# Macaron layer on one core: the attention's sums on GpSimd reordered, its gate product moved to VectorE, its exponentials moved up in ScalarE's order

**Trace summary.** How to read it: one execution, slowest core, us unless ns; L and a number is a source line. 1 busy time by engine, 2 the same in 40 slices (tenths; PEclk the granted TensorE clock), 3 DMA queues, 4 the chain that set the end, 5 groups by cost and what they waited for, 6 DMA issues and landing times.

```text
span 360.0 us, 5575 instructions
## 1 busy us (share of the span) xinstructions
PE 233.9 (65%) x1289; PEld 179.0 (50%) x1294; DVE 251.6 (70%) x860; ACT 182.7 (51%) x484; POOL 195.1 (54%) x203
## 2 busy tenths in 40 slices
PE   2881589999992673485385682645511399999940
PEld 0571448999981221143144361543510289999930
DVE  5888926666663589999999999889760066666620
ACT  1686129888862255136237653321300098888820
POOL 6220077776403778777764255445777116666670
PEclk9996559999998596666867887556555599999995
DMA  7999212433512111001100000001111551111100
GB/s 224 295 291 303 54 44 66 110 100 94 72 51 65 46 51 29 15 15 29 29 0 3 1 0 0 0 27 41 58 58 59 170 182 46 41 46 47 44 13 0
DMA packets 31174, 25.40 MB, mean 71 GB/s; under 512 B 3994, under 2 KB 27433, under 8 KB 31144
## 3 DMA queue, kind: packets, MB, share of 16 engines
q1 hardware_dynamic: 26600, 15.92, 15.2%
q0 software_dynamic: 4544, 9.12, 9.2%
HBM read 13.04 MB, written 12.44 MB: 71 GB/s over the span
## 4 chain that ended last, share of the span: by engine, by line
PE 39%; DVE 28%; POOL 12%; issue 12%; DMA 4%; ACT 2%; SPq 1%; POOLq 0%; DVEq 0%
PE y_ps L1286 10%; POOL slot_scratch L448 8%; PE up_ps L1263 5%; PE up_ps L1264 5%; PE up_ps L1265 5%; PE ht_ps L1275 5%; DVE down_raw L1141 4%; POOL x_xn L453 3%; DVE up_raw L1096 3%; PE tr L1254 3%; DVE rows_stats L716 2%; PE ht_ps L1179 2%; DVE rows_var L725 2%; DVE rows_mean L723 2%; DVE rows_mean L729 1%
## 5 line engine op out<-in xcount | busy, mean ns | idle before, releaser
L956 DVE TENSOR_TENSOR hid<-up_ps,silu 128x256 f32<-128x256 f32 x78 | 33.1, 425 | 35.3 <-ACT silu L579 35.3
L437 POOL DMA_INDIRECT gathered<-xn_scratch,src_tok x39 | 37.3, 956 | 34.5 <-DVE src_tok L938 21.6
L571 ACT ACTIVATE xt_hi<-tr,cols 128x128 fp32r<-128x128 f32 x78 | 28.5, 367 | 48.1 <-PE tr L1254 47.9
L461 POOL DMA_INDIRECT out<-rows_mem,x_xn x36 | 35.4, 983 | 30.6 <-DVE rows_mem L964 15.7
L1286 PEld LDWEIGHTS y_ps<-down_half,ht 128*128 128x128 f32 x312 | 46.2, 190 | 7.4 <-issue 1.2
L1286 PE MATMUL y_ps<-down_half,ht 128*128 x312 | 47.8, 275 | 0.2
L453 POOL DMA_INDIRECT x_xn<-y_scratch,pos_i x32 | 33.5, 1046 | 25.7 <-DMA y_scratch<-y_out 16.9
L947 DVE SCALAR_TENSOR_TENSOR xt_lo<-tr,cols,xt_hi 128x128 fp32r<-128x128 f32 x78 | 27.2, 350 | 28.4 <-ACT xt_hi L571 21.1
L448 POOL DMA_INDIRECT slot_scratch<-rows_mem,pos x32 | 30.8, 963 | 16.2 <-issue 13.5
L1263 PE MATMUL up_ps<-up_hi,xt_hi 128*128 x78 | 38.7, 496 | 0.2
L562 ACT ACTIVATE rows_log<-rows_arg 128x12 f32<-128x12 f32 x13 | 2.8, 213 | 67.8 <-DVE rows_arg L746 67.8
(11 more groups left out here) (221 smaller groups left out, 624.1 us busy)
## 6 DMA issues: line engine op xcount, KB each, us to landing
slot_scratch<-empty_row SPq DMA_DIRECT2D x1, 2808.0 KB, 13.4
x_xn<-slot_scratch SPq DMA_DIRECT2D x13, 216.0 KB, 4.2
y_scratch<-y_out SPq DMA_DIRECT2D x13, 192.0 KB, 2.1
x_xn<-in_L_attn_inputs SPq DMA_DIRECT2D x8, 256.0 KB, 4.0
up_raw<-in_L_ffn_up_w SPq DMA_DIRECT2D x1, 2048.0 KB, 9.5
xn_scratch<-x_xn SPq DMA_DIRECT2D x8, 256.0 KB, 3.7
gathered<-xn_scratch,src_tok POOLq DMA_INDIRECT x39, 2.5
out<-rows_mem,x_xn POOLq DMA_INDIRECT x36, 2.2
```

Of the source, the lines that this page charges most:

```text
L437: pool.indirect_dma_start(gathered[:, j % GATHER_BUFS, :], None, xn_dram, bass.IndirectOffsetOnAxis(ap=src_tok[:, j:j + 1], axis=0)).then_ ...
L461: pool.indirect_dma_start(out_rows, bass.IndirectOffsetOnAxis(ap=token, axis=0), out_buf(j), None, bounds_check=TOKENS - 1, oob_is_err=Fal ...
L956: v.tensor_tensor(hid[:, n % HID_BUFS, :], up_ps[n % 2][:, 0:HID], silu[:, n % 2, :], ALU.mult).then_inc(hid_ready, 1)
```

**Timings so far.**

| what | value |
|---|---|
| time, median of 3 runs | 363.86 us (361.95 to 364.65) |
| the profiled execution, its time and its span | 362.04 us, span 360.0 us |
| busy over the span: PE, DVE, ACT, POOL | 65%, 70%, 51%, 54% |
| busy from 155 to 215 us, DVE | 9.86 us or more of every 10 us |
| granted TensorE clock, 135 to 225 us, in slices of 10 us | 0.66 to 0.84 of full speed |
| start of the reciprocal in steps 2 to 9 | 138.68, 151.85, 164.59, 178.06, 191.37, 203.73, 216.09, 229.19 us |

**Computes.**

```
x = x + 0.5 * ffn(layernorm(x))
# attention
rkv = einsum('blh,hu->blu', layernorm(x), W_rkv) + b_rkv
r, k, v = split(rkv, 3);  r = sigmoid(r);  k = exp(k);  kv = k * v
u1 = scan(lam, kv); u2 = scan(lam, k)          # u[t] = lam * u[t-1] + x[t]
x = x + ((u1 + gamma * kv) / (u2 + gamma * k + 1e-06) * r) @ W_o + b_o
x = x + 0.5 * ffn(layernorm(x))
```

**Change tried.** GpSimd now makes the sum of the numerator (for every batch) and then the denominator of the next batch in one sequence that starts when VectorE has scanned that batch's k; VectorE scans k of batch `i-1` just ahead of the reciprocal of batch `i-2`, and makes the gate's product itself. ScalarE takes the exponentials of batch `i-1`, their two follow-ups and gamma * kv at the head of step `i`, ahead of `seed`.

```
@@ gpsimd
+            def numerator(b):
+                pool.wait_ge(gkv_ready, b + 1)
+                pool.wait_ge(u_kv_ready, b + 1)
+                pool.tensor_tensor(num[:, b % 2, :], num[:, b % 2, :], u_kv[:, b % 2, :], ALU.add).then_inc(num_ready, 1)
             def denominator(b):
-                pool.wait_ge(u_k_ready, b + 1)
                 pool.wait_ge(ex_ready, b + 1)
+                if b >= 1:
+                    pool.wait_ge(den_ready, b)
                 step.after(step.mark(pool.tensor_tensor(den[:, :], u_k[:, b % 2, :], gk[:, b % 2, :], ALU.add)))
                 ...
-            def gated(b):
-                ...
-                pool.wait_ge(inv_ready, b + 1)
-                ...
-                pool.tensor_tensor(gate_t[:, b % 2, :], num[:, b % 2, :], inv[:, b % 2, :], ALU.mult).then_inc(gate_ready, 1)
             for i in range(B + 2):
+                if 1 <= i <= B:
+                    pool.wait_ge(u_k_ready, i)
                 if 2 <= i < B + 2:
-                    denominator(i - 2)
+                    numerator(i - 2)
+                if 1 <= i <= B:
+                    denominator(i - 1)
                 ... (gathers of y)
-                if 2 <= i < B + 2:
-                    gated(i - 2)
@@ scalar
             for i in range(B + DEPTH):
+                if 1 <= i <= B:
+                    keys(i - 1)
+                    keys_rest(i - 1)
+                if 2 <= i < B + 2:
+                    gamma_kv(i - 2)
                 seed(X_GROUPS + i, rows[i % 2])
                 if i > 0:
                     normalise_ffn(i - 1)
                 normalise(i)
-                if DVE_SUMS + 2 <= i < B + 2:
-                    gamma_kv(i - 2)
-                if 1 <= i <= B:
-                    keys(i - 1)
                 if i < B:
                     ... (the copy of xa_t)
-                if 1 <= i <= B:
-                    keys_rest(i - 1)
@@ vector, step i
                 if s is not None:
                     k = ex_k[:, s % 2, :]
-                    ...
-                    v.tensor_tensor_scan(u_k[:, s % 2, :], lam_row[:, :], k, 0.0, ALU.mult, ALU.add).then_inc(u_k_ready, 1)
                 ...
-                if s is not None and s < DVE_SUMS:
-                    ...
-                    v.scalar_tensor_tensor(num[:, s % 2, :], kv[:, :], gamma[:, :], u_kv[:, s % 2, :],
-                                           ALU.mult, ALU.add).then_inc(num_ready, 1)
                 ...
                 rows_9(r, BT * (i - DEPTH) if i >= DEPTH else None, a)
+                if i < 3:
+                    attention_moments(i + 1, range(BT))
+                if 1 <= i <= B:
+                    u = i - 1
+                    dve.wait_ge(ex_k_ready, u + 1)
+                    ...
+                    v.tensor_tensor_scan(u_k[:, u % 2, :], lam_row[:, :], ex_k[:, u % 2, :], 0.0, ALU.mult, ALU.add).then_inc(u_k_ready, 1)
                 if s is not None:
                     dve.wait_ge(den_ready, s + 1)
                     v.reciprocal(inv[:, s % 2, :], den_r[:, s % 2, :]).then_inc(inv_ready, 1)
+                    dve.wait_ge(num_ready, s + 1)
+                    dve.wait_ge(inv_ready, s + 1)
+                    ...
+                    v.tensor_tensor(gate_t[:, s % 2, :], num[:, s % 2, :], inv[:, s % 2, :], ALU.mult).then_inc(gate_ready, 1)
```

More of the change, by code:

```diff
@@ L46 @@
 GATHER_BUFS = 7
-DVE_SUMS = 2
 XT_BUFS = 3
@@ L472, in denominator @@
                 pool.tensor_tensor(den_r[:, b % 2, :], den[:, :], ex_r1[:, b % 2, :], ALU.mult).then_inc(den_ready, 1)
-            def gated(b):
[L476 to L481, removed]
-                pool.wait_ge(inv_ready, b + 1)
-                if b >= 2:
-                    pool.wait_ge(att_done, b - 1)
-                pool.tensor_tensor(gate_t[:, b % 2, :], num[:, b % 2, :], inv[:, b % 2, :], ALU.mult).then_inc(gate_ready, 1)
             pool.wait_ge(route_ready, 1)
@@ L1092, in _ @@
                     k = ex_k[:, s % 2, :]
-                    dve.wait_ge(ex_k_ready, s + 1)
-                    if s >= 2:
-                        dve.wait_ge(den_ready, s - 1)
-                    v.tensor_tensor_scan(u_k[:, s % 2, :], lam_row[:, :], k, 0.0, ALU.mult, ALU.add).then_inc(u_k_ready, 1)
                 moments.after(moments.n)
@@ L1100, in _ @@
                     dve.wait_ge(rkv_done, 3 * s + 2)
-                    if s > DVE_SUMS:
-                        dve.wait_ge(gkv_ready, s - DVE_SUMS)
+                    if s >= 1:
+                        dve.wait_ge(gkv_ready, s)
                     v.scalar_tensor_tensor(kv[:, :], v_ps[s % 2][:, :], bv_c, k, ALU.add, ALU.mult).then_inc(kv_ready, 1)
@@ L1106, in _ @@
                     dve.wait_ge(kv_ready, s + 1)
-                    if s >= 2:
-                        dve.wait_ge(gate_ready, s - 1)
                     v.tensor_tensor_scan(u_kv[:, s % 2, :], lam_row[:, :], kv[:, :], 0.0, ALU.mult, ALU.add).then_inc(u_kv_ready, 1)
@@ L1113, in _ @@
                 next_moment()
-                if s is not None and s < DVE_SUMS:
-                    dve.wait_ge(u_kv_ready, s + 1)
-                    if s >= 2:
-                        dve.wait_ge(gate_ready, s - 1)
-                    v.scalar_tensor_tensor(num[:, s % 2, :], kv[:, :], gamma[:, :], u_kv[:, s % 2, :],
-                                           ALU.mult, ALU.add).then_inc(num_ready, 1)
                 rows_5(r, a)
@@ L1136, in _ @@
                 rows_9(r, BT * (i - DEPTH) if i >= DEPTH else None, a)
+                if i < 3:
[3 more added lines that the diff above has]
+                    dve.wait_ge(ex_k_ready, u + 1)
+                    if u >= 2:
+                        dve.wait_ge(den_ready, u - 1)
+                    v.tensor_tensor_scan(u_k[:, u % 2, :], lam_row[:, :], ex_k[:, u % 2, :], 0.0, ALU.mult, ALU.add).then_inc(u_k_ready, 1)
                 if s is not None:
-                    if s >= 2:
-                        dve.wait_ge(gate_ready, s - 1)
                     dve.wait_ge(den_ready, s + 1)
                     v.reciprocal(inv[:, s % 2, :], den_r[:, s % 2, :]).then_inc(inv_ready, 1)
-                if i < 3:
-                    attention_moments(i + 1, range(BT))
+                    dve.wait_ge(num_ready, s + 1)
+                    dve.wait_ge(inv_ready, s + 1)
+                    if s >= 2:
+                        dve.wait_ge(att_done, s - 1)
+                    v.tensor_tensor(gate_t[:, s % 2, :], num[:, s % 2, :], inv[:, s % 2, :], ALU.mult).then_inc(gate_ready, 1)
                 if i >= DEPTH + ACT_BATCHES:
```

**Estimate beforehand.** The prediction took the seed's loop, 14 to 15 us a step, as the bound: steps 4 to 8 lose 9 us together, steps 1 to 3 lose 4 to 5, about 13 us in all, giving 376 us (366 to 382).

**After the run.** Slower: a run takes 7.0% more time than it did.

The changed kernel takes 388.13 us (median of 10 runs, 386.61 to 395.76), the kernel before 362.07 us (median of 10). The ratio is 1.070, with an interval of 1.066 to 1.074: 26 us slower. The forecast had the sign, and about half the size (13 us, range up to 382).

A forecast was written before the change was run, and what follows sets the result against it.

The forecast's parts named there:

- the gate's product: Product moved from GpSimd to VectorE in the middle stage: forecast to add 0.7 to 1.3 us to VectorE.
- the sign: Whole kernel: slower, by about 13 us; slower by over 1% was given a chance of 0.79.
- The seed's loop: Middle stage, rows_9 through projection, exponentials and seed back to rows_9: 14 to 15 us a step, kernel about 13 us slower.
- The sum is 14 to 15 us: Seed's loop in a step: 9.0 us to r's matmul, 2.8 ScalarE operations, 0.5 seed, 1.6 to 2.0 rows_6 to rows_9.
- the old step: Middle stage before the change: a step takes 12.4 to 13.5 us between reciprocals, bounded by VectorE.
- VectorE's own work: VectorE in the middle stage after the change: about 10.7 us a step.
- The relief from GpSimd: VectorE operations stretched by GpSimd's sums, some 3 us a step: moving the sums under the reciprocal removes most of this.
- The rival of the forecast: Middle stage: TensorE at full clock, r done by 7 us after rows_9, near 351 us; faster by over 1% given 0.12.

**Why the forecast had the direction and half the size.**

**The main cause is the place of the gathers on GpSimd, and the forecast left it out.** Each engine here has one order of instructions, and in the trace a gather starts only when what stands ahead of it is done: at 191.37, where the last product ends at 191.22. The change put a wait for VectorE's scan of k (at the end of the step) and three operations of 1.27 us ahead of the four gathers (the indirect transfers of y, the first ffn's result) that VectorE needs in the middle of the next step. This made a loop: 1.2 us of scan, 4.0 of sums and products, 5.8 of gathers, 1.6 until the data has landed, 3.7 for the sum x + y and the statistics to the end of rows_9, and the scan again: 16.4 us a step, against 12.4 to 13.5 before. With the seed put back ahead of the exponentials and the gathers left late the kernel took 386.71 us, with the gathers ahead of GpSimd's sums as well 364.07: 22.6 us by the gathers alone (20 to 29 us by the interval of the ratio, 1.056 to 1.080). With the gathers early and the seed left late it took 376.59. The trace of the changed kernel shows it as four waits of 4.7 to 4.8 us for the gathered y in steps 3 to 6.

**The seed's loop was right, in mechanism and in size.** The seed is ScalarE's logarithm and exponential between rows_5 and rows_6 of the layernorm. The forecast said that the exponentials, placed ahead of the seed on ScalarE, close a loop of 14 to 15 us through normalising, transpose, output matmul and projection, and cost about 13 us. With the gathers issued early and the seed left late, the kernel took 376.59 us, 12.5 us above the kernel before, with a wait for the seed in every one of steps 1 to 8, of 0.5 us in step 3 and 2.3 to 5.2 us in the others. Steps 4 to 8 were 8.8 us longer in its trace than before (9 were forecast) and the stretch up to the end of step 3 5.2 us (4 to 5). The forecast of 376 us is the time of that kernel, not of the changed one. The size holds only with GpSimd's new order: in the kernel before, the same order on ScalarE alone cost 21 us.

**The step that failed** is the choice of what bounds a step, in the sentence "The sum is 14 to 15 us, over both VectorE's 10.7 and the old step": it compared two paces, VectorE's own work and the seed's loop, and there was a third, the loop through GpSimd's gathers at 16.4 us, which the forecast put at nothing. GpSimd was looked at only as the engine that disturbs VectorE, not as a queue in which transfers stand. The trace before had it: gathers of 1.06 us each, four to a step, issued between GpSimd's sums.

**The two costs do not add.** 22.6 and 12.5 us are what each order costs alone, 24 to 26 both. Where the gathers come last (steps 3 to 6) an earlier seed is worth nothing, 65.3 us from the reciprocal of step 2 to that of step 6 and 64.5 in the changed kernel, and the seed put back alone gave 1.4 us by the medians, 4 at most. The gathers put back alone gave 11.5.

**The relief from GpSimd was real, and was spent.** The forecast said that VectorE would need 10.7 us a step, 2 less than before. With gathers and seed both early the time was 364.07 us against 364.13, and VectorE was busy for 12.0 us a step, against 12.7. In the six steps 3 to 8 the operations that had been stretched beside GpSimd gave back 8.3 us, 1.4 a step of the 3 that were forecast; the gate's product took 7.0 us, 1.17 each, within the 0.7 to 1.3 that was forecast; another operation on rows_mean still took 1.23 or 1.24 us and not 0.16 in five of the six, beside GpSimd's sums, which started 0.9 to 1.9 us into the reciprocal there; and 2.8 us of waits for the seed were left. In four of those five the sum followed the end of gamma kv by 0.13 us. That these late starts come from the exponentials' place on ScalarE is read from one trace, and no run without it shows it. The Trainium skill, page "SBUF — State Buffer", section "Who interferes with whom", says that a VectorE instruction with at most one SBUF input outside its two-port modes does not contend with GpSimd, and one with two SBUF inputs contends with a GpSimd instruction that reads SBUF. The trace of the changed kernel agrees: under the reciprocal GpSimd's sums take 1.27 us and the reciprocal keeps its 3.33 us, while the gate's product takes 1.13 us beside the last of them and 0.69 after the last reciprocal, where none of them runs.

**The rival of the forecast**, a TensorE at full clock that lets the loop fall to VectorE's pace and gives 351 us, did not come about: with the gathers early and the seed late, from 125 to 245 us, the granted clock was 0.61 to 0.72 of full, a mean of its two levels of 1.2 and 2.4 GHz, and r was done 9.1 to 11.1 us after rows_9 in steps 4 to 6, not 7 (in step 5, 194.84 against 185.70). In steps 1 to 7 TensorE had idled for 4.9 to 6.5 us ahead of each batch's four transposes, and they took 1.11 or 1.12 us, in steps 4 to 6 at a granted clock of 0.50; in step 0 of the kernel before they took 0.66 us at a granted clock of 1.00.

What stays open: no run held TensorE's clock at full, so what the clock costs in these loops isn't shown. And no run tried the exponentials behind the normalising with GpSimd's new order, so whether the rearranged sums can gain anything with an untouched ScalarE order isn't shown.

**What to carry to other kernels.**

Before work is moved within an engine's order, list everything that stands behind it in that order, transfers above all: a wait put ahead of a gather delays the data by that wait and by what follows it, and here cost 22.6 us over the stage. For each engine whose order changes, follow one full turn of the loop (issue, landing, use, and back to the wait) and take the longest; when one loop over the old pace has been found, keep looking, since the costs of two do not add and mending the shorter gives little (here 1 to 4 us). Sums that are to hide under one instruction must fit under it with what follows: 3.8 us under 3.33 us still stretched the gate's product from 0.69 to 1.13 us, and where they started 0.9 to 1.9 us into the reciprocal, a small operation behind it went from 0.16 to 1.23 us as well.

**What the runs showed that was not expected.**

The same late seed cost 21 us in the kernel before and 12.5 us in the changed one with its gathers early, though it made VectorE wait longer in the second. From the first sum to the last reciprocal, VectorE's idle time grew by 17.4 us in the kernel before and its busy time by 4.1; in the changed one, against the same kernel with the seed early, its idle time grew by 21.6 us, but its busy time fell by 7.2. The traces show where: with the late seed GpSimd's sums stand in the short chain behind the seed in the first, and start 0.17 us into the reciprocal in the second. The same small operation (128x12) takes 0.17 us, or 1.80 us beside a 1.27 us sum of GpSimd, and what this costs depends on whether it is on the loop at that moment.

Gathers take longer beside VectorE's work as well: of the four of a step, the one issued beside VectorE's scan of kv (192.74, 1.21 us) takes 1.78 us, against 0.94 and 0.95 for the two behind it (from 192.93 to 197.20 us), which adds to the very loop that bound the kernel. In the kernel before the one beside that scan (160.08) takes 1.88 us, and the two behind it 0.94. That the scan is what slows them is read from this coincidence; no run moved it.
